# Routing the second expert layer from transposes of raw x with a centred router

### What does this kernel compute?

```python
def _layernorm(x, axis=-1, eps=1e-05):
    m = jnp.mean(x, axis=axis, keepdims=True)
    v = jnp.var(x, axis=axis, keepdims=True)
    return (x - m) / jnp.sqrt(v + eps)

def _L0_ffn_ref(x, gate_up_proj, down_proj, router_w):   # 2048 tokens, D = 512, 8 experts, H = 352
    h = x.reshape(-1, D)
    logits = h @ router_w.T
    probs = jax.nn.softmax(logits, axis=-1)
    vals, idx = lax.top_k(probs, 2)
    vals = vals / vals.sum(axis=-1, keepdims=True)
    ...
    # for each expert: y = silu(h @ gate.T) * (h @ up.T) @ down.T; out += weight * y

x = x + 0.5 * _L0_ffn_ref(_layernorm(x), gate_up_proj, down_proj, router_w)
x = x + _L0_attn_ref(_layernorm(x), w_qkv, w_out, b_out)
x = x + 0.5 * _L0_ffn_ref(_layernorm(x), gate_up_proj, down_proj, router_w)
```

### What was edited?

The centred router is the router less its mean over D, so that a product of raw x with it equals the product of x less its mean; the scale by 1/std is put on the differences of logits ahead of the softmax. In the second layer TensorE transposes x instead of h. The means of the router's columns come from one product with ones and two DVE instructions at the kernel's start. In the second layer the normalization runs behind the copies of the transposes, and the splits of the second expert's weights behind that: ACT's in one piece, DVE's in two pieces inside the routing. In the first layer, part of the products that sum the router's chunks are moved ahead of the last routing product.

```diff
--- before.py
+++ after.py
@@ -133,6 +133,7 @@
     WARM_UP = 14
     WARM_TABLES, WARM_FRONTS = ((10, 8, 10), (8, 3, 5)), (0, 4, 2, 4)
     WARM_OWN, WARM_QUERIES = 6, 2
+    RAW_ROUTED = (False, True)
 
     HT_BY_DVE = ((2, 3, 4, 5, 6), ())
     FIRST_LISTS, LISTS_BEFORE = (2, 4), 2
@@ -270,6 +271,7 @@
         ones_f = sb(ctx, "ones_f", [P, DH])
         block_weight = sb(ctx, "block_weight", [P, 2, QUERIES])
         router = sb(ctx, "router", [P, (KC - 1) * NE + P // KC])
+        router_sum, unread = sb(ctx, "router_sum", [P, NE]), sb(ctx, "unread", [P, 1])
 
         gu_raw0 = sb(ctx, "gu_raw0", [P, GU_COLS])
         gu_hi = sb(ctx, "gu_hi", [P, 2, GU_COLS], F32R)
@@ -441,6 +443,7 @@
 
         unit_full, hT_full, routed = sem("unit_full"), sem("hT_full"), sem("routed")
         logits_full, prefix_full, table_full = sem("logits_full"), sem("prefix_full"), sem("table_full")
+        router_summed, router_centred = sem("router_summed"), sem("router_centred")
         values_full = sem("values_full")
         rows_full, gate_full, up_full = sem("rows_full"), sem("gate_full"), sem("up_full")
         acts_full, y_full, kept_full = sem("acts_full"), sem("y_full"), sem("kept_full")
@@ -1248,12 +1251,12 @@
                 if step in STEP_SPLITS:
                     split_gu(*STEP_SPLITS[step])
 
-            split_gu(GU_BASE[1] + 1, range(GU_CHUNKS - 1))
-            std(slice(0, QT))
-            split_gu(GU_BASE[1] + 1, range(GU_CHUNKS - 1, GU_CHUNKS))
-            normalize(2 * TT, groups_done[0], range(QT))
+            nc.scalar.activation(unread[:], const[:, ROW:ROW + 1], ACT.Sqrt)
             for t in range(QT):
                 hT_of(1, t)
+            std(slice(0, QT))
+            normalize(2 * TT, groups_done[0], range(QT))
+            split_gu(GU_BASE[1] + 1)
             front(blocks.plain[1][0])
             route(1)
             run_blocks(act, 1, lambda plain: None, start, finish, sweep(1))
@@ -1300,6 +1303,14 @@
                                     ALU.subtract).then_inc(dn_lo_done, 1)
 
             groups_done = [0]
+
+            def centre_router():
+
+                dve.wait_ge(router_summed, 1)
+                link(v.tensor_reduce(router_sum[:], ps[:, LOGITS_BANK, 0:KC * NE].rearrange("p (c e) -> p e c", e=NE), AX.X, ALU.add))
+                by_chunk = router[:, 0:KC * NE].rearrange("p (c e) -> p c e", e=NE)
+                v.scalar_tensor_tensor(out=by_chunk, in0=router_sum[:].unsqueeze(1).to_broadcast([P, KC, NE]), scalar=-1.0 / D,
+                                       in1=by_chunk, op0=ALU.mult, op1=ALU.add).then_inc(router_centred, 1)
 
             def variance(ts):
                 for t in range(ts.start, ts.stop):
@@ -1374,6 +1385,7 @@
                 link(v.tensor_tensor(is_past[:, :, 0:KB], const[:, SLOT_ROW:SLOT_ROW + KB].unsqueeze(1).to_broadcast([P, NE, KB]),
                                      counts_f[:].unsqueeze(2).to_broadcast([P, NE, KB]), ALU.is_ge))
                 if m:
+                    split_gu(GU_BASE[1] + 1, range(0, 2))
                     front(blocks.plain[m][0])
                 list_rows(m, 0)
                 if m == 0:
@@ -1384,11 +1396,14 @@
                         list_rows(m, e - 1)
 
                 link(v.tensor_reduce(top[:, ts, :], logits[:, ts, :], AX.X, ALU.max))
-                v.tensor_tensor(shifted[:, ts, :], logits[:, ts, :], top[:, ts, :].to_broadcast([P, T, NE]),
-                                ALU.subtract).then_inc(shifted_ready, 1)
+                below_top = v.tensor_tensor(shifted[:, ts, :], logits[:, ts, :], top[:, ts, :].to_broadcast([P, T, NE]), ALU.subtract)
+                if RAW_ROUTED[m]:
+                    link(below_top)
+                    below_top = v.tensor_tensor(shifted[:, ts, :], shifted[:, ts, :],
+                                                ln[:, 4, ts].unsqueeze(2).to_broadcast([P, T, NE]), ALU.mult)
+                below_top.then_inc(shifted_ready, 1)
                 list_rows(m, FIRST_LISTS[m] - 1)
-                if m == 0:
-                    split_gu(0)
+                split_gu(GU_BASE[1] + 1, range(2, GU_CHUNKS)) if m else split_gu(0)
 
             def place_rows(m, es):
 
@@ -1687,6 +1702,8 @@
             for n in range(TT // PER):
                 dve.wait_ge(x_in[n], 16)
                 variance(slice(n * PER, (n + 1) * PER))
+                if n == 0:
+                    centre_router()
                 if n:
                     rstd(slice((n - 1) * PER, n * PER))
             rstd(slice(TT - PER, TT))
@@ -1849,7 +1866,6 @@
             acts_pad()
             variance(slice(0, QT))
             rstd(slice(0, QT))
-            split_gu(GU_BASE[1] + 1)
             logitsT_of(1, 0)
             route(1)
             run_blocks(dve, 1, lambda plain: None, start, lambda i, before: None, sweep(1))
@@ -1904,26 +1920,48 @@
                     done = (0, TT)[m] // PER + n
                     if done >= 2:
                         pe.wait_ge(logitsT_copied, done - 1)
+                    if m == n == 0:
+                        pe.wait_ge(router_centred, 1)
                     for c in range(KC):
                         mm = pe.matmul(ps[c * P // KC:(c + 1) * P // KC, ROUTE_BANK + n % 2, 0:PER * P], router[:, c * NE:c * NE + P // KC],
                                        hT[:, done % 2, c, :], start=True, stop=True, tile_position=(0, c * P // KC))
                     mm.then_inc(routed, 1)
 
+                def tile(t):
+
+                    if not RAW_ROUTED[m]:
+                        pe.wait_ge(h_ready, (0, 2 * TT)[m] + t + 1)
+                        return h_tile(m, t)
+                    if m == 0:
+                        pe.wait_ge(x_in[t // PER], 16)
+                    else:
+                        wait_drained(pe, ("O", t))
+                    return x_sb[:, t, :]
+
+                def sum_chunks(n):
+
+                    pe.wait_ge(logitsT_copied, (0, TT)[m] // PER + n + 1)
+                    for t in range(n * PER, (n + 1) * PER):
+                        mm = pe.matmul(ps[:, LOGITS_BANK, t * NE:(t + 1) * NE], logitsT[:, t * P:(t + 1) * P], const[:, PICK:PICK + NE],
+                                       start=True, stop=True)
+                    return mm
+
                 for t in range(T):
-                    pe.wait_ge(h_ready, (0, 2 * TT)[m] + t + 1)
+                    of = tile(t)
                     if t >= len(HT_BANKS):
 
                         wait_hT(pe, m, t - len(HT_BANKS))
                     elif m:
                         wait_hT(pe, 0, TT - len(HT_BANKS) + t)
-                    transpose_h(ps[:, HT_BANKS[t % 4], :], h_tile(m, t)).then_inc(hT_full, 1)
+                    transpose_h(ps[:, HT_BANKS[t % 4], :], of).then_inc(hT_full, 1)
                     if t % PER == PER - 1 and t >= PER:
                         route(t // PER - 1)
+                early = range(T // PER - 2) if m == 0 else range(0)
+                for n in early:
+                    sum_chunks(n)
                 route(T // PER - 1)
-                for t in range(T):
-                    pe.wait_ge(logitsT_copied, ((0, TT)[m] + t) // PER + 1)
-                    mm = pe.matmul(ps[:, LOGITS_BANK, t * NE:(t + 1) * NE], logitsT[:, t * P:(t + 1) * P], const[:, PICK:PICK + NE],
-                                   start=True, stop=True)
+                for n in range(len(early), T // PER):
+                    mm = sum_chunks(n)
                 mm.then_inc(logits_full, 1)
 
                 warm_up(WARM_TABLES[m][0])
@@ -1978,6 +2016,7 @@
             def front_by_products(b):
 
                 pe.wait_ge(first_marked, 1)
+                pe.wait_ge(h_ready, 2 * TT + QT)
                 pe.wait_ge(rows_lo, blocks.n[b] - 1)
                 for c in range(KC):
                     for t in range(QT):
@@ -2176,6 +2215,8 @@
             pe.wait_ge(const_in, 48)
 
             warm_up()
+            pe.matmul(ps[:, LOGITS_BANK, 0:KC * NE], ones_f[:, 0:1].to_broadcast([P, P]), router[:, 0:KC * NE],
+                      start=True, stop=True).then_inc(router_summed, 1)
             most = dispatch(0)
             run_blocks(pe, 0, fronts, wide_start, wide_finish, sweep(0), most)
```

### What does the profiler show before the change?

One profiled execution on the slowest core, in us unless ns is written; L12 is line 12 of the kernel. 1 busy time (PEld: TensorE's weight loads), 2 busy tenths in 40 slices (PEclk: granted clock), 3 DMA queues, 4 the chain that ended last, 5 costly groups with the idle time before them and its releaser, 6 DMA issues.

```text
span 452.7 us, 8007 instructions; the slowest of 8 cores (442.4 to 452.7 us)
## 1 busy us (share of the span) xinstructions
PE 404.9 (89%) x2931; PEld 316.8 (70%) x2931; DVE 314.2 (69%) x728; ACT 221.6 (49%) x358; POOL 110.1 (24%) x123
## 2 busy tenths in 40 slices
PE   3787999999999899999898799997979977899994
PEld 3476988988998787677776566564555666787862
DVE  3976657755754658899745477698999865467646
ACT  1724455655553746226641645447368143365720
POOL 0004143334335220000001034143345402033100
PEclk9996999999999999999998999999999999699999
DMA  7973356755766643736404622132850487299212
GB/s 203 359 220 125 113 143 209 250 168 197 251 167 232 211 118 126 205 98 158 115 7 116 193 71 61 43 71 63 245 194 1 165 297 225 46 251 283 108 46 112
DMA packets 23027, 70.92 MB, mean 157 GB/s; under 512 B 4868, under 2 KB 7428, under 8 KB 20418
## 3 DMA queue, kind: packets, MB, share of 16 engines
q1 hardware_dynamic: 18770, 58.65, 43.3%
q0 software_dynamic: 4208, 11.65, 8.7%
HBM read 53.91 MB, written 9.44 MB: 140 GB/s over the span
## 4 chain that ended last, share of the span: by engine, by line
PE 61%; DVE 19%; DMA 9%; issue 4%; ACT 4%; POOL 1%; SPq 0%; DVEq 0%; POOLq 0%; ACTq 0%
PE ps L1878 28%; PE ps L2043 8%; DMA rows<-h_rows,token_row 5%; PE ps L2256 4%; PE ps L2228 4%; PE ps L2099 4%; DMA pair<-y_rows 3%; PE ps L1974 3%; DVE block_max L1726 2%; PE ps L2268 2%; DVE gu_lo L1280 1%; DMA x_sb<-x 1%; DVE stats L1306 1%; PE ps L2333 1%; PE ps L2236 1%
## 5 line engine op out<-in xcount | busy, mean ns | idle before, releaser
L1280 DVE TENSOR_TENSOR gu_lo<-gu_raw,gu_hi 128x704 fp32r<-128x704 f32 (+1 forms) x67 | 55.8, 863 | 31.5 <-ACT gu_hi L953 28.1
L832 POOL DMA_INDIRECT rows<-h_rows,token_row x31 | 34.8, 1124 | 100.2 <-DVE result_row L1420 91.6
L953 ACT ACTIVATE gu_hi<-gu_raw 128x704 fp32r<-128x704 f32 (+1 forms) x68 | 49.7, 756 | 12.5 <-PE ps L2333 9.5
L1726 DVE TENSOR_REDUCE block_max<-ps 128x4 f32<-128x512 f32 x64 | 42.1, 687 | 14.2 <-PE ps L2228 13.9
L1242 ACT ACTIVATE pair<-ps 128x1024 f32<-128x1024 f32 x32 | 32.7, 1021 | 21.3 <-PE ps L2268 21.0
L934 POOL TENSOR_TENSOR x_sb<-x_sb,block_weight 128x256 f32<-128x256 f32 x27 | 20.5, 760 | 75.4 <-DVE block_weight L1769 74.9
L842 POOL DMA_INDIRECT y_rows<-y_sb,result_row x20 | 21.2, 1059 | 67.2 <-ACT y_sb L1053 65.0
L2043 PE MATMUL ps<-dn_hi,actsT 128*128 128x512 f32 (+3 forms) x102 | 35.8, 408 | 0.0
L1878 PE MATMUL ps<-rowsT_hi,gu_hi 128*128 128x288 f32 (+1 forms) x192 | 34.9, 304 | 0.2 <-issue 0.2
L1895 PE MATMUL ps<-const 128*128 128x128 f32 x194 | 27.4, 299 | 7.3 <-DVE counts L1686 7.3
L1878 PE MATMUL ps<-rowsT_hi,gu_lo 128*128 128x288 f32 (+1 forms) x192 | 33.5, 295 | 0.3 <-issue 0.3
(11 more groups left out here) (212 smaller groups left out, 877.4 us busy)
## 6 DMA issues: line engine op xcount, KB each, us to landing
gu_raw<-w_gu SPq DMA_DIRECT2D x14, 1408.0 KB
dn_raw<-w_dn SPq DMA_DIRECT2D x12, 768.0 KB, 7.7
pair<-y_rows SPq DMA_DIRECT2D x10, 512.0 KB, 4.9
kst<-kT_hi SPq DMA_DIRECT2D x62, 64.0 KB, 2.0
gu_raw<-w_attn SPq DMA_DIRECT2D x3, 1024.0 KB
dn_more<-w_dn SPq DMA_DIRECT2D x4, 768.0 KB, 12.4
x_sb<-w_gu SPq DMA_DIRECT2D x2, 1408.0 KB, 9.5
x_sb<-x SPq DMA_DIRECT2D x4, 512.0 KB, 7.5
```

The costliest lines, as they stand in the source:

```text
L832: nc.gpsimd.indirect_dma_start(out=rows[0:rows_of_block, slot, :], out_offset=None, in_=h_rows, in_offset=bass.IndirectOffsetOnAxis(ap=tok ...
L953: nc.scalar.activation(gu_hi[:, j % 2, cols], gu_raw[place][:, cols], ACT.Copy).then_inc(gu_hi_done, 1)
L1280: v.tensor_tensor(gu_lo[:, j % 2, cols], gu_raw[raw_place(j)[0]][:, cols], gu_hi[:, j % 2, cols].bitcast(F32), ALU.subtract).then_inc(gu_l ...
L1726: v.tensor_reduce(block_max[:, q, half * HALF_BLOCKS:(half + 1) * HALF_BLOCKS, h], bank.rearrange("p (j k) -> p j k", k=P), AX.X, ALU.max) ...
```

### What were the times without the change?

| what | value |
|---|---|
| median of 3 runs | 455.53 us |
| profiled execution | 454.51 us |
| its span on the slowest core (core 1) | 452.7 us |
| spans of cores 0 to 7 | 451.8, 452.7, 452.3, 448.5, 448.7, 443.3, 442.4, 449.8 us |
| busy on core 1 | PE 89%, DVE 69%, ACT 49%, POOL 24% |
| chain that ended last | PE 61%, DVE 19%, DMA 9% |
| DVE low parts of weights, L1280, 128x704 | mean 863 ns each |
| DMA share on core 1, 373.4 to 380 us | 0.90, at 306 GB/s |
| granted PE clock on core 1, 387 to 392 us | 0.50 |

### Faster or slower?

Slower: a run takes 1.6% more time than it did.

The changed kernel takes 462.98 us (median of 4 runs, 461.66 to 464.67) against 455.7 us of the kernel before in the same comparison: ratio 1.0162, 95% interval 1.013 to 1.0193, or 7.4 us slower.

A forecast was written before the change was run, and what follows sets the result against it. It took DVE, in order and on the path at the start, and the second layer's routing and gather as the places that matter: 455.5 + 3.0 - 0.5 - 1.0 = 457.0 us, range 454.0 to 459.2 us.

The forecast's parts named there:

- the stall at the start: Kernel start: DVE waits for a product behind 28 warm-up products, resumes 3.2 us later, slipping the first layer; costs 3.0 us.
- the moved work that was priced at nothing: Second layer: normalization, its store and the splits run in time that was idle; no cost counted.
- the late load: Second layer: fifth expert's weights wait until near 383 us, leaving the queue empty during the third block's gather; gains 1 us.
- the sums of the router's chunks: Kernel start: chunk sums put ahead of the last routing product give back perhaps 0.2 us.
- Raw routing: Second layer: raw transposes start 0.9 us earlier, DVE's copy of routed logits near 368.1 instead of 368.62 us; gains 0.5 us.

### Why was the prediction wrong?

The forecast was 457.0 us, with 459.2 us as its upper end; measured were 462.98 us. The direction was right. Three steps of its sum failed: the stall at the start was priced too low, the moved work that was priced at nothing cost time, and the late load, priced as a gain, gave none.

**The stall at the start, priced at 3.0 us.** The forecast said that DVE would stand still until TensorE had done its 28 warm-up products and that the slip would reach the whole first layer. That mechanism is right. The stall itself moved the next variance by 4.0 us (9.4 to 13.3 us in the median core) rather than 3.2 us: the 28 products took 4.72 us on the core that the forecast read, and 5.37 us on the same core in the changed kernel. What the step left out is TensorE: with its first tile late it idles behind the warm-up, the granted clock is 0.50 from 18 to 25 us where it was 1.00, and eight transposes take 1.97 us instead of 1.36 us. That adds some 2 us, so the first logits come 6.1 us later (24.2 to 30.3 us). Nor did the sums of the router's chunks, put ahead of the last routing product and priced at 0.2 us of gain, show any: with the router's sum moved ahead of the warm-up, the logits came 14.9 us behind the variance, as before. In the whole kernel the stall costs 5.0 us: with the splits of the second expert's weights put back to their old place, the kernel took 1.0045 of the time before with the stall and 0.9936 without it. (With the second layer as before and the start alone changed it was 1.0075, 3.4 us.)

**Raw routing, priced at 0.5 us of gain.** The forecast was that DVE's copy of the routed logits would have to wait for its chain of five small instructions behind ScalarE's square root, and it did. The size was off: the copy would start 7.9 us behind the attention's last product on core 1 and started 7.2 us behind it (8.4 us before). With the splits in their old place the part from the attention's end to the products that count the ranking's choices (the count, from here on) fell from 11.7 to 10.4 us, a gain of 1.3 us; with them moved it rose to 12.1 us. The step "normalization, its store and the splits run in time that was idle" failed: POOL's quarter of the second expert's split, 1.68 us, had run beside the variances before and now fell on the 15 comparisons that rank the logits. One of them took 1.69 us, as long as POOL's whole instruction, and it was so on all eight cores. With POOL made to wait until the count, that hold was gone, but a small cast behind it took 1.66 us and nothing was won (ratio 1.0097 against 1.0053; the intervals overlap).

**The late load, priced at 1 us of gain.** No gain came. The forecast saw that the fifth expert's load would wait for DVE's last piece and took the empty queue as help for the gather of the third block's rows. The traces show the load issued 11.6 to 13.2 us behind the count and its first packet 13.2 to 15.7 us behind it, when that gather is done or nearly so. Yet the gather was no shorter: from its issue to the products that read its rows it took 5.3 us in the median core of both kernels (3.6 to 6.2 us before, 3.8 to 7.6 us changed). On core 1 it took 7.53 us instead of 5.40 us, and for its first 4 us no packet of the load was on its way; what slowed it is not known. What the step missed is that DMA time in the second layer is short further on. Before, 2.9 MB (this load and the two behind it) were issued ahead of the count. Now they fill the stretch from 12 to 24 us behind it (share 0.92 instead of 0.41, means of the cores), and the stretches behind are fuller too: from 36 to 48 us 0.95 instead of 0.84, from 48 to 60 us 0.29 instead of 0.07. On the slowest core ScalarE then waits 0.56, 1.67 and 1.43 us for three loads of weights in a row, where it waited for none before; on the other seven cores no such wait over 0.3 us stands in the traces. In the median core the part behind the count grew from 79.7 to 82.5 us. With the stall and the splits both put right, and only this load and the two behind it held back by a wait until 10 us behind the count, the kernel went from 0.9936 to 1.0115 of the time before, 8 us: a late load can by itself cost more than these 2.9 us. How much of them it did cost in the changed kernel was not separated from the splits' own work on DVE and ScalarE between the experts.

**The main cause of the measured outcome** is thus two costs of like size. One is the wait of DVE for a product queued behind the warm-up at the kernel's start, 5.0 us. The other is the move of the second expert's splits, 5.3 us: with the router's sum put ahead of the warm-up, the kernel took 1.0053 of the time before with the splits moved and 0.9936 with them in their old place. Of these, POOL's hold on DVE takes 1.5 us ahead of the count, and the part behind the count is some 2.9 us longer in the median core (79.7 to 82.6 us); that is 4.4 of the 5.3 us, and what makes the rest, in the core that ends last, was not traced. In the changed kernel the lower clock has a share in that part, before any packet of the late load: on five of eight cores the products that make the first expert's rows ended 4.6 to 5.1 us behind the count instead of 3.5 to 3.6 us, at a granted clock of 0.50 for part of the way, and the first gather was issued 8.3 to 8.8 us behind it instead of 7.3 to 7.4 us. With the router's sum moved two cores showed this, with the splits in their old place none. Against the two costs stand 2.9 us of gain: with both put right, the changed kernel takes 0.9936 of the time before (0.9913 to 0.996). The half of the forecast's sum that rested on time being idle, or on a queue being empty, was where it went wrong in kind; the start went wrong in size.

What stays open: in the profiled execution of the changed kernel, cores 2 and 3 lost some 5 us more than the others in the last experts of the first layer. On core 3 TensorE stood in gaps put down to "issue" from 152.5 to 156.5 us, 2.7 us in all, which name no other engine; core 0 of the kernel before has 1.6 us of such gaps at about 150 us. From the first expert's products to those that add the last expert's rows, the two cores took 141 and 142 us, the other six 133.6 to 136.9 us, and the cores of the kernel before at most 137.4 us; one core each of three experiments took 139 to 140 us. It lengthens the slowest core of that one execution; what makes it is not known. And how much of the 2.9 us of gain is the 1.3 us of raw routing, and how much the queue, was not separated.

### What carries over to other kernels?

A one-off product that a setup step needs belongs ahead of the warm-up products, not behind them: the engine that waits is in order, and the warm-up is undone when its consumer is late. Before a piece of work is moved off the path, list what its end releases: here a split's end frees a buffer, the buffer a load, and the sync engine's program order everything behind that load. A quiet stretch of the queue is not a gain if a full one follows it.

### What did the runs show of the hardware?

One GpSimd tensor_tensor of 128x704 (1.68 us) held a single DVE tensor_tensor with two inputs in SBUF, of the kind that takes 0.16 us, for 1.69 us, and in another run a 128x2 cast from SBUF to SBUF for 1.66 us. Both began just behind GpSimd's instruction, by 0.03 us, and ended with it; the 14 other comparisons had been done ahead of it. In the kernel before, the same GpSimd instruction ran beside two variances with one input each, which took 0.64 and 0.67 us (0.68 us at the kernel's start). The Trainium skill (SBUF — State Buffer, Who interferes with whom) says this: the port pair that the two engines share is taken for a whole instruction, by a DVE operation with two SBUF inputs or a copy or cast in a two-port mode, and the other blocks. The trace agrees, with 1.69 us for the first kind; that the cast of 1.66 us was in such a mode no trace shows.

The gather of the third block's 128 rows took 3.52 us at the least (core 6 before). With a load of weights issued 0.6 us behind it, it took 7.89 us on core 5, and from its issue to the products that read its rows 10.3 us in the median core instead of 5.3 us. In the changed kernel 7.53 us were reached with no packet of such a load on its way for the first 4 us.
